# A delta rule of 64 pipelined steps: loop with barriers against one written-out block, weights split in two parts, another order on each engine

**Trace summary.** The page is one execution under the profiler, slowest core; times in us unless marked ns, Lnnn a source line. Parts: engine busy times, 40 slices in busy tenths (PEclk is TensorE's granted clock), DMA queues, the critical chain, the costliest instruction groups (busy, mean ns, idle before and its releaser), DMA issues. The chain is left out here.

```text
span 5107.6 us, 115745 instructions
## 1 busy us (share of the span) xinstructions
PE 4345.9 (85%) x46054; PEld 3512.6 (69%) x46054; DVE 3308.5 (65%) x6041; ACT 1936.2 (38%) x4093; POOL 1883.2 (37%) x2065
## 2 busy tenths in 40 slices
PE   4788888888888888888888888689998688699998
PEld 4677677677677677677677677577787344477777
DVE  3777777777777777777777778454555455354454
ACT  2444444444444444444444444222222233122222
POOL 1343444344354343444434434233332211133332
PEclk8888898888888888888888889699999789599999
DMA  1000000000000000000000000000000000000000
GB/s 37 4 10 8 4 10 8 4 10 8 4 10 8 4 10 8 4 10 8 4 10 2 10 2 2 30 17 26 26 15 17 1 1 1 30 27 16 27 15 17
DMA packets 20856, 59.67 MB, mean 12 GB/s; under 512 B 4176, under 2 KB 11216, under 8 KB 18128
## 3 DMA queue, kind: packets, MB, share of 16 engines
q1 hardware_dynamic: 20304, 52.09, 3.0%
HBM read 49.98 MB, written 2.10 MB: 10 GB/s over the span
## 5 line engine op out<-in xcount | busy, mean ns | idle before, releaser
L812 DVE SCALAR_TENSOR_TENSOR d_cv<-d_raw,d_tabk,d_cv 128x512 f32<-128x512 f32 x768 | 689.6, 898 | 85.8 <-ACT d_cv L720 67.7
L995 POOL TENSOR_TENSOR d_bh<-d_gm,cf 128x512 f16<-128x512 f32 x128 | 194.5, 1519 | 1117.2 <-DVE d_gm L861 1117.2
L1520 POOL TENSOR_TENSOR f_eil<-f_ea,f_eih 128x512 fp32r<-128x512 f32 x256 | 330.1, 1291 | 711.0 <-ACT f_eih L1489 711.0
L1580 DVE SCALAR_TENSOR_TENSOR f_ea<-f_eth,f_bank 128x512 f32<-128x512 f32 x256 | 176.2, 688 | 468.8 <-ACT f_eth L1503 468.8
L1503 ACT ACTIVATE f_eth<-f_bank 128x512 f32<-128x512 f32 x256 | 153.0, 598 | 794.5 <-PE f_bank L222 794.5
L222 PE MATMUL f_bank<-f_xh,f_guh 128*128 128x512 f32 x1024 | 415.4, 406 | 33.5 <-PEq L112 19.9
L222 PE MATMUL f_bank<-f_xl,f_guh 128*128 128x512 f32 x1024 | 407.0, 397 | 0.0
L222 PE MATMUL f_bank<-f_xh,f_gul 128*128 128x512 f32 x1024 | 403.9, 394 | 0.0
L222 PE MATMUL a_bank<-a_xh,a_wh 128*128 128x512 f32 x512 | 234.2, 457 | 140.6 <-issue 116.2
L1535 PE MATMUL f_bank<-f_dph,f_eih 128*128 128x256 f32 x1024 | 331.6, 324 | 13.7 <-POOL f_eil L1520 13.7
L710 ACT ACTIVATE d_raw<-a_bank 128x512 f32<-128x512 f32 x256 | 151.8, 593 | 425.0 <-PE a_bank L222 423.9
(11 more groups left out here) (305 smaller groups left out, 12321.3 us busy)
## 6 DMA issues: line engine op xcount, KB each, us to landing
f_gur<-in_gu SPq DMA_DIRECT2D x16, 1024.0 KB, 4.9
a_wr<-in_w SPq DMA_DIRECT2D x16, 768.0 KB, 4.2
f_dpr<-in_dp SPq DMA_DIRECT2D x16, 512.0 KB, 5.7
a_wor<-in_wout SPq DMA_DIRECT2D x16, 256.0 KB, 4.0
x<-in_x SPq DMA_DIRECT2D x1, 2048.0 KB, 8.4
f_sel<-in_sel SPq DMA_DIRECT2D x16, 128.0 KB, 2.1
out_x<-x SPq DMA_DIRECT2D x1, 2048.0 KB, 7.5
b_wr<-in_wqk SPq DMA_DIRECT2D x1, 1024.0 KB, 4.8
```

Source lines behind the costliest of these rows:

```text
L812: m = nc.vector.scalar_tensor_tensor(y, raw[:, blk, :, j:j + P], tap(s.par, blk, j), y, ALU.mult, ALU.add)
L995: nc.gpsimd.tensor_tensor(bh[:, hs(h), :], bn[:, hs(h), :], tile_of(core.ident, HU), ALU.add).then_inc(M["bh_ready"].handle, 1)
L1520: nc.gpsimd.tensor_tensor(il[:, g, :], a3[:, m % 2, :], ih[:, g, :].bitcast(F32), ALU.subtract).then_inc(M["il"].handle, 1)
L1580: nc.vector.scalar_tensor_tensor(a1[:, m % 2, :], th[:, m % 2, :], 1.0, bank[m % 2][:, :], ALU.add, ALU.mult).then_inc(M["a1"].handle, 1)
```

**Timings so far.**

| what | before |
|---|---|
| median of 3 runs (lowest to highest) | 5111.76 us (5110.31 to 5112.7) |
| the profiled execution's own time | 5109.28 us |
| its span in the trace | 5107.6 us |
| mean granted TensorE clock | 0.885 |
| busy, share of the span | PE 85%, PEld 69%, DVE 65%, ACT 38%, POOL 37% |

**Computes.**

```python
x = x + attn_a(layernorm(x))
# attn_a, for NUM_K = 16 heads of q and k, two v and z each, D = 128
qkvz = h @ W_qkvz;  b, a = h @ W_ba
q, k, v = silu(causal_conv4(q, k, v));  q, k = l2norm(q) * D**-0.5, l2norm(k)
g = -exp(A_log) * softplus(a + dt_bias);  beta = sigmoid(b)
def step(state, inp):                       # 512 tokens, one after the other
    state = state * exp(gt)
    delta = (vt - kt @ state) * bt
    state = state + outer(kt, delta)
    return state, qt @ state
core = core * rsqrt(mean(core * core) + EPS) * norm_weight * silu(z)
return core @ W_out
...
```

**Change tried.** The 64 steps and two steps of filling are written out in one block. The loop, the barriers and the clears between blocks are gone, and counts of semaphores run on through all steps. The split of the weights is cut in two halves, the columns of q, k and v, and those of z: the first half of the next head is split behind the v1 projection of the last chunk, the second half behind its z1 in the next slot. The order on the four engines is changed, and the convolution's three passes may be placed apart. Clears of semaphores are put together by ranges, in all parts of the kernel.

```diff
 def clear(nc, sems):
-    for s in sems:
-        nc.gpsimd.sem_clear(s)
+    nums = sorted(set(s.num for s in sems))
+    while nums:
+        n = 1
+        while n < len(nums) and nums[n] == nums[0] + n:
+            n += 1
+        nc.gpsimd.sem_clear(range(nums[0], nums[0] + n))
+        nums = nums[n:]
     nc.all_engine_barrier()
...
+    part = lambda half: slice(4 * P, WCOLS) if half else slice(0, 4 * P)
+
+    def split_hi(act, half):
+        nc.scalar.activation(wh[:, :, part(half)], wr[:, :, part(half)], ACT.Copy).then_inc(M["w_hi"].handle, 1)
...
+        elif name in ("W0", "W1"):
+            half = int(name[1])
+            h = s.head if half else s.head + 1
+            if s.c == (0 if half else CHUNKS - 1) and 0 < h < NUM_K:
+                act.wait_ge(w_loaded, 16 * (h + 1))
+                M["pm_mm"].wait(act, s.k - half, USE["z1" if half else "v1"] + 1)
+                split_hi(act, half)
...
-        tensor="""c ks|p q|c qs.0|i D|i KK|p k|p v0|p v1|c qs.1|c dl.0|i E|c dl.1|i P0|c o.0|i T0|c o.1|i P1|
-            p sum|i T1|c s.0|i P2|c s.1|i T2|p z0|i P3|p kt|i T3|c gt.0|i P4|c gt.1|i T4|c out.0|i P5|i TR0|
-            c out.1|i T5|p z1|p kc|i TR1|i F|p vt0|p vt1|i N""",
-        vector="""c ks|c qs.0|p qc|i KK|i B|p kc_|c qs.1|p qg|c dl.0|i S|p kg|c dl.1|i V0|i P0|c o.0|c o.1|i V1|i P1|
-            p v0c|p sum|i V2|i P2|c s|i V3|i P3|c ga|i V4|i P4|p v0g|p v1c|i P5|p z0|p kt|p v1g|p z1|i F|c out""",
-        scalar="""p q|p q0|i D|p k|p k0|p qt|p kt_|p sqq|p v0|p v00|p sqk|i T0|c osq.0|i T1|p v1|c osq.1|i T2|
-            p v10|i T3|p v0t|c gt|i T4|p z0|p v1t|i TR0|i T5|p z1|i TR1|p kc|p vt0|p vt1|i N""",
-        gpsimd="""p q|i D0|p k|i BH.0|p v0|i BH.1|i BL.0|c ss|c d2.0|i BL.1|c d2.1|i PT.0|c ro.0|p v1|c ro.1|i PT.1|
-            p sum""").items()}
+        tensor="""c ks.0|p q|c ks.1|i D|i KK.0|c qs.0|i KK.1|p k|c qs.1|p v0|p v1|i E|c dl|i P0|c o.0|i T0|c o.1|i P1|
+            p sum|i T1|c s|i P2|p z0|i T2|i P3|p kt|i T3|c gt.0|i P4|c gt.1|i T4|c out.0|i P5|i TR0|c out.1|
+            i T5|p z1|i TR1|i F.0|p kc|i F.1|p vt0|p vt1|i N""",
+        vector="""c ks|p qc.1|p qc.2|i KK.0|p qc.3|i KK.1|i B.0|c qs|i B.1|p kc_|i S|p qg|i V0|c dl|i P0|p kg|c o.0|
+            p v0c.1|i V1|i P1|c o.1|p v0c.2|p v0c.3|i V2|c s.0|i P2|c s.1|c ga.0|p sum|i V3|i P3|c ga.1|i V4|
+            i P4|p v0g|p v1c|p z0|i P5|p kt|c out.0|p v1g|c out.1|p z1|i F""",
+        scalar="""p q|p q0|i D.0|p W1|p k|i D.1|p k0|p qt|p kt_|p sqq|p v0|p v00|i T0|p sqk|p v1|c osq.0|i T1|p W0|
+            c osq.1|i T2|p v10|i T3|p v0t|c gt|i T4|p z0|p v1t|i TR0|i T5|i TR1|p z1|p kc|p vt0|p vt1|i N""",
+        gpsimd="""p q|i D0|p k|p W1|c ss.0|i BH.0|c ss.1|i BH.1|p v0|c d2.0|p v1|c d2.1|i BL.0|c ro.0|i BL.1|c ro.1|
+            p W0|i PT|p sum""").items()}
...
+    def slots(engine, stage, extra, order):
+        for t in range(STEPS + 2):
+            extra(engine, t)
+            run = {strand: Step(t - back) for strand, back in (("p", 0), ("i", 1), ("c", 2)) if 0 <= t - back < STEPS}
             for strand, name in order:
...
-        block_of(runs, i, last=last)
-        clear(nc, handles)
-
-    with nc.Fori(0, NUM_K // 2 - 1) as i:
-        body(i)
-    body(NUM_K // 2 - 1, last=True)
```

More of the change, by code:

```diff
@@ L30 @@
 RING = 2
-STEPS_A_BODY = 2 * CHUNKS
+STEPS = NUM_K * CHUNKS
 LEAF = 32
@@ L410, in delta_rule @@
         pm_mm=11, raw_ready=4, halo_ready=4, tap_ready=4, conv_ready=4, conv_own=8, tanh_ready=4, gated=4, squared=2, sums_read=1,
-        rk_ready=1, rk_own=2, kt_ready=1, kc_ready=1, z_tanh=2, z_ready=2, v_ready=2, w_hi=1, w_lo=1, fact_ready=1, wo_ready=1,
+        rk_ready=1, rk_own=2, kt_ready=1, kc_ready=1, z_tanh=2, z_ready=2, v_ready=2, w_hi=2, w_lo=2, fact_ready=1, wo_ready=1,
         gm_ready=2, d_mm=2, et_ready=2, kk_mm=2, kqm_ready=2, bn_ready=2, bh_ready=2, bl_ready=2, pt_ready=2,
@@ L450, in delta_rule, with __init__ @@
     class Step:
-        def __init__(self, n, k, fact=-1, weights=-1, project=-1, invert=-1, chain=-1, wo=-1):
+        def __init__(self, n):
             self.c = n % CHUNKS
@@ L458, in __init__ @@
             self.two = n % 2
[L459 to L462, removed]
+            self.head = n // CHUNKS
+            self.par = self.head % 2
+            self.k = n
+            self.chain = n - 2
     def bank_free(eng, s, use):
@@ L474, in ring_free, with split_lo @@
             M["qs_mm"].wait(eng, s.chain)
+    part = lambda half: slice(4 * P, WCOLS) if half else slice(0, 4 * P)
+    def split_hi(act, half):
+        nc.scalar.activation(wh[:, :, part(half)], wr[:, :, part(half)], ACT.Copy).then_inc(M["w_hi"].handle, 1)
+    def split_lo(pool, h, half):
+        M["w_hi"].wait(pool, h, half + 1)
+        nc.gpsimd.tensor_tensor(wl[:, :, part(half)], wr[:, :, part(half)], wh[:, :, part(half)].bitcast(F32), ALU.subtract
+                                ).then_inc(M["w_lo"].handle, 1)
     digit = lambda name, letter: name[0] == letter and name[1:].isdigit()
@@ L482, in pe_stage @@
             if blk == 0:
-                M["w_hi"].wait(pe, s.weights, 1)
-                M["w_lo"].wait(pe, s.weights, 1)
+                M["w_hi"].wait(pe, s.head, 1)
+                M["w_lo"].wait(pe, s.head, 1)
             bank_free(pe, s, name)
@@ L500, in pe_stage @@
             h = int(name[1])
+            M["w_hi"].wait(pe, s.head, 2)
+            M["w_lo"].wait(pe, s.head, 2)
             bank_free(pe, s, name)
@@ L535, in pe_stage @@
         elif name == "KK":
-            M["kc_ready"].wait(pe, s.project)
-            M["gated"].wait(pe, s.project, 1)
+            M["kc_ready"].wait(pe, s.k)
+            M["gated"].wait(pe, s.k, 1)
             for h in halves:
@@ L662, in pe_stage @@
                 M["qs_ready"].wait(pe, s.k, h + 1)
-                M["u_next"].wait(pe, s.invert, U_FULL + h + 1)
+                M["u_next"].wait(pe, s.k, U_FULL + h + 1)
                 if s.c == 0:
@@ L672, in pe_stage @@
                 M["d1_ready"].wait(pe, s.k, h + 1)
-                M["pt_ready"].wait(pe, s.invert, h + 1)
+                M["pt_ready"].wait(pe, s.k, h + 1)
                 for u in range(HU):
@@ L696, in pe_stage @@
                 M["gt_ready"].wait(pe, s.k, h + 1)
-                M["wo_ready"].wait(pe, s.wo)
+                M["wo_ready"].wait(pe, s.head)
                 for j in range(HB):
@@ L716, in act_stage @@
             M["halo_ready"].wait(act, s.k, blk + 1)
-            M["fact_ready"].wait(act, s.fact)
+            M["fact_ready"].wait(act, s.head)
             M["gated"].wait(act, s.k if blk >= 2 else s.k - 1, (blk - 2) % BLKS + 1)
@@ L805, in dve_stage @@
             M["halo_ready"].wait(dve, s.k, blk + 1)
-            M["fact_ready"].wait(dve, s.fact)
+            M["fact_ready"].wait(dve, s.head)
             y = cv[:, blk % 2, :, :]
             own = M["conv_own"]
-            for j in range(1, TAPS):
+            for j in (halves if len(halves) == 1 else range(1, TAPS)):
                 if j > 1:
@@ L893, in dve_stage @@
         elif name == "ks":
-            M["fact_ready"].wait(dve, s.fact)
+            M["fact_ready"].wait(dve, s.head)
             for h in halves:
                 if s.c == 0:
-                    M["v_ready"].wait(dve, s.project, 2)
+                    M["v_ready"].wait(dve, s.k, 2)
                     M["out_mm"].wait(dve, s.k - 1, h + 1)
@@ L947, in dve_stage @@
                 M["o_sum"].wait(dve, s.k, h + 1)
-                M["z_ready"].wait(dve, s.project, 2)
+                M["z_ready"].wait(dve, s.k, 2)
                 for u in range(HU * h, HU * h + HU):
@@ L983, in pool_stage @@
         elif name == "D0":
-            M["fact_ready"].wait(pool, s.fact)
+            M["fact_ready"].wait(pool, s.head)
             for h in halves:
@@ L1028, in pool_stage @@
                                         ).then_inc(M["s_scaled"].handle, 1)
+        elif name in ("W0", "W1"):
+            half = int(name[1])
+            h = s.head if half else s.head + 1
+            if s.c == (0 if half else CHUNKS - 1) and 0 < h < NUM_K:
+                M["pm_mm"].wait(pool, s.k - half, USE["z1" if half else "v1"] + 1)
+                split_lo(pool, h, half)
         elif name == "ro":
@@ L1049, in delta_rule @@
-        scalar="""p q|p q0|i D|p k|p k0|p qt|p kt_|p sqq|p v0|p v00|p sqk|i T0|c osq.0|i T1|p v1|c osq.1|i T2|
-            p v10|i T3|p v0t|c gt|i T4|p z0|p v1t|i TR0|i T5|p z1|i TR1|p kc|p vt0|p vt1|i N""",
-        gpsimd="""p q|i D0|p k|i BH.0|p v0|i BH.1|i BL.0|c ss|c d2.0|i BL.1|c d2.1|i PT.0|c ro.0|p v1|c ro.1|i PT.1|
-            p sum""").items()}
-    def slots(engine, stage, runs, extra, order):
-        for slot, run in enumerate(runs):
-            extra(engine, slot)
+        tensor="""c ks.0|p q|c ks.1|i D|i KK.0|c qs.0|i KK.1|p k|c qs.1|p v0|p v1|i E|c dl|i P0|c o.0|i T0|c o.1|i P1|
+            p sum|i T1|c s|i P2|p z0|i T2|i P3|p kt|i T3|c gt.0|i P4|c gt.1|i T4|c out.0|i P5|i TR0|c out.1|
```

(113 more changed lines are left out.)

**After the run.** Run time went down by 6.2%.

The kernel after took 4795.41 us (median of 4 runs, 4791.37 to 4799.85) against 5111.03 us (4 runs) before. The ratio is 0.9385, with a 95% interval of 0.9369 to 0.9402. That is 316 us less; the forecast was 172 us less. The profiled execution took 4799.85 us.

What follows compares the result with a forecast made beforehand. TensorE was taken to set the pace in the delta rule. Savings of 72 (boundaries), 10 (filling and clearing), 52 (split) and 45 us (order) sum to 179 us: 5112 to 4933, rounded to 4940 us, range 4860 to 5025 us.

Steps and rivals of the forecast that it cites:

- A boundary costs about 9 us, eight of them 72 us, and 10 us of filling and clearing: Between delta-rule blocks: a boundary costs about 9 us; eight go, saving 72 us, plus some 10 us of filling and clearing.
- The split of the weights in halves saves 3.5 us for each of 15 heads, 52 us: At a new head's first projection: splitting halves early removes a 3.97 us wait, taken as 3.5 us each, 52 us.
- The new order nets 0.7 us a slot, 45 us: In each of 64 delta-rule steps: waits removed by the new order, less new waits, save 0.7 us, 45 us.
- The wait of 2.3 us before the second dl product: In each step TensorE waited 2.29 us for VectorE's qs half; putting qs ahead of the convolution saves 147 us at most.
- A wait between T2 and P3: With T2 and P3 adjacent, TensorE waits for ScalarE's eviction, about 1 us a step, a loss of 64 us in all.
- That denser products raise the clock I count as nothing: On TensorE in the delta rule: any gain from denser products raising the granted clock was counted as nothing.

**Why the prediction failed on the size.**

The direction was right and the time was not: forecast 4940 us, with a range down to 4860 us, measured 4795 us. The main cause of the gain is the new order of the engines, and within it, that TensorE's granted clock no longer falls as often. With the old order and the whole split put back into the written-out kernel, it took 4999 us; so the order with the split is worth 204 of the 316 us, and the loop, the barriers and the single clears 112 us (4999 against 5111 us). With the whole split alone put back it took 4810 us, so the order by itself is worth 189 us. Over the delta rule 162 us of that is the same products in less busy time, at a clock of 0.95 in place of 0.88, and only 30 us is waiting.

**"A boundary costs about 9 us, eight of them 72 us, and 10 us of filling and clearing."** Right for the 72 us. A slot with a boundary took 54.4 us and the like slot without one 44.2 us, 10.2 us; the written-out kernel with the old order saved 76 us over the delta rule, cut from its first row sum to its last. Its ordinary slots were no shorter (191.2 us for four, in both). The rest of the 112 us is 36 us, against the 10 us of filling and clearing.

**The clears of semaphores in the rest of the kernel.** They make the most of that difference. With them single again and nothing else changed, the kernel took 4822 us, 27 us more.

**"The split of the weights in halves saves 3.5 us for each of 15 heads, 52 us."** Mis-sized. With the whole split put back alone, the kernel took 4810 us: 14 us, with runs from 4797 to 4821 us, so hardly clear of scatter. The wait of nearly 4 us did go, as the trace shows, and with it 35 us of TensorE's idle time. But the slot in which a head begins is still 47.6 us long against 44.0 us for its neighbour, as it was 51.3 against 47.9 us before: its clock is 0.89 against 0.96, and its busy time 42.0 against 39.4 us. The time taken from the wait went in good part into low clock, there and in the neighbouring slots (22 us of busy time). Why halves lower the clock of slots in which nothing is split was not settled.

**"The new order nets 0.7 us a slot, 45 us."** As a sum of waits this was near: the order took 30 us of TensorE's waiting away. The terms were seen in part. The wait of 2.3 us before the second dl product went, but TensorE now waits in front of E for GpSimd, 125 us in all where it had been 19 us, which the prediction did not name; and the kt product waits 84 us in all for the row sum on VectorE. A wait between T2 and P3 came as forecast, 0.55 us instead of 1 us: with the middle of TensorE's order put back as it was, the kernel took 4760 us, 36 us less, where I had put that loss at 64 us. As a sum of time the step fell short, 45 us against 189 us, because it left out the larger term.

**"That denser products raise the clock I count as nothing."** This is the step that failed: a term put at nothing that measured 162 us for the order alone. From the kernel before to the one after, over the delta rule, TensorE ran the same products in 2472 us of busy time where it had needed 2627 us, 155 us less, while its idle time fell by 127 us, 62 us of which belong to the boundaries. The clock was 0.93 where it had been 0.87. What shows that this is clock and not waiting is the kernel with only the head of the slot in the old order (qs in halves far apart, dl in halves around E, the convolution in one piece): it took 4926 us, 130 us more than the kernel after, with 318 us of idle time against 313 us, but 134 us more of busy time and a clock of 0.88. The median one of the 1024 o products took 421 ns in it, against 275 ns in the kernel after. The trace of the kernel before could have shown it: the median o product took 421 ns there against 274 ns at the least, and after it takes 275 ns.

In the slots looked at, the first fall came behind short waits. Before, in a usual slot, TensorE was busy 1.33 of 4 us, and in the 16 us from there the clock fell twice. After, it was busy 2.23 of 4 us at the same place and the clock stayed up. The Trainium skill, "TensorE: Matmul & The Clock Gate", section "A second HAM failure mode: psum-queue depth-cycling", says of another kernel that frequent short pauses between groups of matmuls are enough to make the clock swing between its two levels. This trace agrees for the first fall: the longest wait of the slot was 2.3 us, and the clock in the 4 us behind it was 0.57. The second fall, to 0.67 over 4 us, fits less well, as TensorE had been busy without a wait for some 7 us before it, from 726.2 to 733 us.

But the length of one wait does not decide it. After, the clock stayed up behind a wait of 1.76 us in front of E and fell behind one of 1.84 us at the same place of another slot. With 8 added products in the gap before the second dl, in the old order, the kernel took 5053 us, 54 us more than the old order alone: in the slot looked at the clock held through the added products, fell at the next wait of 1.14 us, and stayed low for some 10 us.

What stays open: the head of the slot carries 130 us of the 204, the middle of TensorE's order costs 36, and the halves bring 14 or so. The other 96 us or so belong to the rest of the order (both ends of the slot, ScalarE, GpSimd) and to how the parts act on each other; they were not taken apart. Nor was the wait of E for GpSimd, the largest that is left. Which rule of activity makes the clock fall at one wait and not at a like one was not settled either.

**What to carry to other kernels.**

Price a change of order by two sums, TensorE's idle time and its busy time for the same products; the second shows what the clock costs, here 134 us for some 312 us more at the low level, 0.43 us for each, in the pair that differs in the head of the slot alone. Where a kernel is bound by TensorE and its windows swing between 0.5 and 1, look at what the engine did before each fall, and try other orders there; here it was the head of the slot that held the clock (130 us), while more products between the small levels held none and added products made it slower. Try each part of the new order alone, since one part of this one cost 36 us. Barriers and single clears of semaphores are worth counting: about 10 us for a boundary with its clears, and 0.08 us for each clear.

**What the runs showed of the hardware that was not expected.**

- How much the low clock varies with the order alone: 10.5 us of low time in an ordinary slot before (clock 0.89 over 47.9 us), 3.5 us after (0.96 over 44.0 us), and none in two slots of four with the whole split (1.00 over 42.6 and 42.9 us).
- The clock also fell where TensorE had waited for nothing in the 7 us before: in the kernel before it was busy without a gap from 726.2 us on, and the clock fell at 733 us.
- Taking a wait away can give nothing back: with the split's wait of 4.82 us a period of four slots took 177.4 us, and without that wait 177.9 us (44.09 + 42.20 + 43.96 + 47.64).
- Eight products added before the second dl filled its gap, with the clock up through it, and made the kernel 54 us slower.
- Clearing semaphores in ranges saved 27 us in a kernel that clears some hundreds of them.
